# Relative attention: positions' queries from weights of their own, stacked straight from PSUM

### What is the reference?

```python
# per head of 8 numbers, 16 heads, 512 tokens
q = xn @ Wq + bq;  k = xn @ Wk + bk;  v = xn @ Wv + bv
p = sinusoidal_pe(S, D) @ Wp
content = einsum('bihd,bjhd->bhij', q + u_bias, k)
pos = einsum('bihd,jhd->bhij', q + v_bias, p)
pos = _relative_shift(pos)       # pads one column and re-reads the rows: row i takes its neighbour's query beyond the diagonal
attn = softmax((content + pos) * dh ** -0.5)
x = x + gate * (einsum('bhij,bjhd->bihd', attn, v) @ Wo + bo)
```

### Which lines change?

A second pair of weight sets, `wq_own`, is made by GpSimd in the raw-weight buffer once the last raw load is split: the query weights times the factor for the earlier and for the later token. The positions' queries then come from two accumulating products per group, each with its own offset in `hx`. The query weights are scaled by SCALE in place, so that PSUM holds final values up to the bias. ScalarE reads each projection once, multiplied by a mask with a masked bias, and writes the (negated) rounded part; VectorE adds it to the PSUM bank and the bias in one instruction. Group 1's keys and groups 2 and 3 are projected, rounded and stacked at heads 0, 1, 2, 3, 4, 6 and 7. The clock-keeping products ahead of the first scores go from 30 to 3.

```diff
@@ class Prepared, biases
-        pool.tensor_scalar(self.bqu[:], self.braw[:, 0, :], SCALE, None, ALU.mult)
-        pool.tensor_scalar(self.bqv[:], self.braw[:, 1, :], SCALE, None, ALU.mult)
+        pool.tensor_scalar(self.bias[:, 0:2, :], self.braw[:, 0:2, :], SCALE, None, ALU.mult).then_inc(step, 1)
+        pool.tensor_copy(self.bias[:, 2, :], cols[:, 3, :]).then_inc(step, 1)
+        pool.wait_ge(step, 5)
+        pool.tensor_scalar(self.masked[:, 0:2, :], self.bias[:, 0:2, :], self.k["neg_lo_q"], None, ALU.mult)
+        pool.tensor_scalar(self.masked[:, 2, :], self.bias[:, 2, :], self.k["neg_lo_k"], None, ALU.mult)
@@ add_relative_attention
-        query_bank = lambda g: ps[:, (0, 6, 7, 7)[g], :]
+        position_bank = lambda g: ps[:, (6, 6, 7, 7)[g], 0:QX]
+        query_bank = lambda g: ps[:, (0, 7, 7, 7)[g], 0:TQ]
@@ TensorE
             def project_values():
-                pe.wait_ge(query_read, 4)
-                pe.wait_ge(a_summed, 2)
+                pe.wait_ge(a_stacked, 2)
 ...
+            def project_positions(g):
+                if g == 1:
+                    pe.wait_ge(a_stacked, 1)
+                if g >= 2:
+                    pe.wait_ge(k_stacked, g)
+                for i in range(2):
+                    mm = pe.matmul(position_bank(g), wq_own[:, i, g, :], hx[:, 1 - i:1 - i + QX], start=(i == 0), stop=(i == 1), skip_group_check=True)
+                mm.then_inc(position_done, 1)
+
             def project_queries(g):
                 if g >= 2:
-                    pe.wait_ge(key_read, 2 * g)
-                pe.matmul(query_bank(g)[:, 0:QX + 1], wqk[:, 0, g, :], hx[:, 0:QX + 1], start=True, stop=True).then_inc(query_done, 1)
+                    pe.wait_ge(a_stacked, g + 1)
+                if g == 3:
+                    pe.wait_ge(o_normed, 1)
+                pe.matmul(query_bank(g), wqk[:, 0, g, :], hx[:, 1:TQ + 1], start=True, stop=True).then_inc(query_done, 1)
 
             def project_keys(g):
-                if g >= 2:
-                    pe.wait_ge(a_summed, g + 1)
-                    pe.wait_ge(query_read, 2 * (g + 1))
+                if g >= 1:
+                    pe.wait_ge(q_stacked, g + 1)
 ...
+            pe.wait_ge(*start["scaled"])
+            project_positions(0)
             project_queries(0)
+            frequencies(0)
             project_keys(0)
-            keep_clock(pe, k, S(2), 10)
+            keep_clock(pe, k, S(2), 3)
+            diagonal(0)
+            frequencies(1)
+            project_positions(1)
             project_queries(1)
-            frequencies(0)
-            project_keys(1)
-            keep_clock(pe, k, S(2), 6)
-            diagonal(0)
-            pe.wait_ge(q_stacked, 1)
-            keep_clock(pe, k, S(0), 6)
-            frequencies(1)
-            keep_clock(pe, k, S(0), 8)
 ...
-                ahead, keys = 2 + n // 2, n % 2
-                if ahead < NG:
-                    (project_keys if keys else project_queries)(ahead)
+                for at, project, group in ((0, project_keys, 1), (1, project_positions, 2), (2, project_queries, 2), (3, project_keys, 2),
+                                           (4, project_positions, 3), (6, project_queries, 3), (7, project_keys, 3)):
+                    if n == at:
+                        project(group)
@@ ScalarE
-            def read_positions(g):
-                act.wait_ge(query_done, g + 1)
-                wait_past(act, a_summed, g)
-                act.activation(a_part[:], query_bank(g)[:, 0:QX], ACT.Identity, bias=bqv[:, g:g + 1], scale=k["scale_late"]).then_inc(a_read, 1)
+            def round_positions(g):
+                act.wait_ge(position_done, g + 1)
+                wait_past(act, a_stacked, g)
+                act.activation(a_hi[:], position_bank(g), ACT.Identity, bias=masked[:, 1, g:g + 1], scale=k["neg_lo_q"]).then_inc(a_rounded, 1)
 ...
-                act.activation(qs[:], query_bank(g)[:, 1:TQ + 1], ACT.Identity, bias=bqu[:, g:g + 1], scale=SCALE).then_inc(query_read, 1)
-                act.activation(q_hi[:], query_bank(g)[:, 1:TQ + 1], ACT.Identity, bias=bqu[:, g:g + 1], scale=SCALE).then_inc(query_read, 1)
+                act.activation(q_hi[:], query_bank(g), ACT.Identity, bias=masked[:, 0, g:g + 1], scale=k["neg_lo_q"]).then_inc(q_rounded, 1)
 ...
-                act.activation(ks[:], key_bank(g), ACT.Identity, bias=cols[:, 3, g:g + 1], scale=1.0).then_inc(key_read, 1)
-                act.activation(k_hi[:], key_bank(g), ACT.Identity, bias=cols[:, 3, g:g + 1], scale=1.0).then_inc(key_read, 1)
+                act.activation(k_hi[:], key_bank(g), ACT.Identity, bias=masked[:, 2, g:g + 1], scale=k["neg_lo_k"]).then_inc(k_rounded, 1)
-            def round_positions(g):
-                act.wait_ge(a_summed, g + 1)
-                wait_past(act, a_stacked, g)
-                act.copy(a_hi[:], a_sum[:]).then_inc(a_rounded, 1)
@@ VectorE
-            def sum_positions(g):
 ...
-                ve.scalar_tensor_tensor(out=a_sum[:], in0=query_bank(g)[:, 1:QX + 1], scalar=k["scale_early"], in1=a_part[:],
-                                        op0=ALU.mult, op1=ALU.add).then_inc(a_summed, 1)
 ...
-                ve.scalar_tensor_tensor(out=ast[g % 2][:], in0=a_hi[:].bitcast(F32), scalar=k["neg_lo_q"], in1=a_sum[:],
-                                        op0=ALU.mult, op1=ALU.add).then_inc(a_stacked, 1)
+                ve.scalar_tensor_tensor(out=ast[g % 2][:], in0=position_bank(g), scalar=bias[:, 1, g:g + 1], in1=a_hi[:].bitcast(F32),
+                                        op0=ALU.add, op1=ALU.add).then_inc(a_stacked, 1)
 ...
-            sum_positions(1)
             join(0)
             rotate(1)
+            stack_positions(1)
 ...
-                if n == 0:
-                    stack_keys(1)
-                for step, first_n in ((sum_positions, 1), (stack_positions, 2), (stack_queries, 2), (stack_keys, 3)):
-                    ahead, odd = divmod(n - first_n, 2)
-                    if not odd and 0 <= ahead < NG - 2:
-                        step(2 + ahead)
+                for at, stack, group in ((0, stack_keys, 1), (1, stack_positions, 2), (2, stack_queries, 2), (3, stack_keys, 2),
+                                         (4, stack_positions, 3), (6, stack_queries, 3), (7, stack_keys, 3)):
+                    if n == at:
+                        stack(group)
                 if n + 1 < NH:
                     join(n + 1)
@@ GpSimd, after the last raw weights are split
+        wq_own = raw[:, 0, :].rearrange("p (i g n) -> p i g n", i=2, g=NG)
 ...
+                for i, n in enumerate(("scale_early", "scale_late")):
+                    pool.tensor_scalar(wq_own[:, i], wqk[1][:, 0], k[n], None, ALU.mult).then_inc(wq_scaled, 1)
+                pool.wait_ge(wq_scaled, 2)
+                pool.tensor_scalar(wqk[1][:, 0], wqk[1][:, 0], SCALE, None, ALU.mult).then_inc(wq_scaled, 1)
```

More of the change, by code:

```diff
@@ L794, with __init__ @@
 class Prepared:
-    def __init__(self, nc, ctx, cols, gate, xP):
+    def __init__(self, nc, ctx, cols, gate, xP, k):
         sb = lambda n, s, d=F32: ctx.enter_context(nc.sbuf_tensor(f"rel_{n}", s, d))
-        self.cols, self.gate, self.xP = cols, gate, xP
+        self.cols, self.gate, self.xP, self.k = cols, gate, xP, k
         self.diag = [sb(f"diag{i}", [P, NQ, T + REG0[1]]) for i in range(2)]
@@ L802, in __init__ @@
         self.a_pad = [sb(f"apad{h}", [P, QX], F32R) for h in range(HG)]
-        self.bqu, self.bqv, self.braw, self.gbo = sb("bqu", [P, NG]), sb("bqv", [P, NG]), sb("braw", [P, 2, NG]), sb("gbo", [P, 1])
+        self.bias, self.masked, self.braw = (sb(n, [P, 3, NG]) for n in ("bias", "bmask", "braw"))
+        self.gbo = sb("gbo", [P, 1])
         self.bias_step = nc.alloc_semaphore("rel_bst")
@@ L817, in biases, with add_relative_attention @@
         pool.wait_ge(step, 3)
-        pool.tensor_scalar(self.bqu[:], self.braw[:, 0, :], SCALE, None, ALU.mult)
-        pool.tensor_scalar(self.bqv[:], self.braw[:, 1, :], SCALE, None, ALU.mult)
+        pool.tensor_scalar(self.bias[:, 0:2, :], self.braw[:, 0:2, :], SCALE, None, ALU.mult).then_inc(step, 1)
[3 more added lines that the diff above has]
+        pool.tensor_scalar(self.masked[:, 2, :], self.bias[:, 2, :], self.k["neg_lo_k"], None, ALU.mult)
     def add_bias(self, pool):
         pool.tensor_scalar(self.xP[:, 0:TQ], self.xP[:, 0:TQ], self.gbo[:], None, ALU.add)
-def add_relative_attention(nc, ps, xP, hx, vall, wqk, wv, bv, wpst, output, cols, tables, early, k, start, background):
+def add_relative_attention(nc, ps, xP, hx, vall, wqk, wq_own, wv, bv, wpst, output, cols, tables, early, k, start, background):
     NH = NG * HG
@@ L846, in add_relative_attention @@
         TAIL, TAIL2 = ps[:, 7, 0:TQ], ps[:, 7, TQ:2 * TQ]
-        query_bank = lambda g: ps[:, (0, 6, 7, 7)[g], :]
+        position_bank = lambda g: ps[:, (6, 6, 7, 7)[g], 0:QX]
+        query_bank = lambda g: ps[:, (0, 7, 7, 7)[g], 0:TQ]
```

(80 more changed lines are left out.)

### Where does the old version spend its time?

How to read it: one execution, slowest core, us unless ns; L and a number is a source line. 1 busy time by engine, 2 the same in 40 slices (tenths; PEclk the granted TensorE clock), 3 DMA queues, 4 the chain that set the end, 5 groups by cost and what they waited for, 6 DMA issues and landing times. The chain is left out here.

```text
span 274.3 us, 4823 instructions; the slowest of 8 cores (272.5 to 274.3 us)
## 1 busy us (share of the span) xinstructions
PE 250.1 (91%) x1665; PEld 188.1 (69%) x1665; DVE 174.9 (64%) x421; ACT 145.2 (53%) x272; POOL 131.6 (48%) x192
## 2 busy tenths in 40 slices
PE   1698889889999899999978999999999999799996
PEld 1544655556557568878755677789989895599894
DVE  1529573685421689999985695878858562481663
ACT  4530353536483474445633856765647556469910
POOL 9632979678941039980062278547866500000000
PEclk9999999999999999999999999999999999999999
DMA  5484131402200042300010800000000000000000
GB/s 129 153 256 102 24 131 42 153 2 79 86 3 0 0 155 76 97 0 1 2 39 20 307 1 0 1 2 0 2 2 2 0 2 0 2 0 2 1 0 19
DMA packets 6055, 13.02 MB, mean 47 GB/s; under 512 B 1808, under 2 KB 3472, under 8 KB 5904
## 3 DMA queue, kind: packets, MB, share of 16 engines
q1 hardware_dynamic: 6032, 12.72, 15.2%
HBM read 12.59 MB, written 0.13 MB: 46 GB/s over the span
## 5 line engine op out<-in xcount | busy, mean ns | idle before, releaser
L614 ACT ACTIVATE cau_pT<-ps 128x512 f32<-128x512 f32 (+1 forms) x48 | 24.4, 528 | 29.7 <-PE ps L508 29.3
L672 DVE TENSOR_REDUCE cau_negmax<-ps 128x2 f32<-128x256 f32 (+3 forms) x32 | 25.6, 821 | 12.2 <-PE ps L484 12.1
L1186 DVE CUSTOM_DVE_ANT_0 ps<-ps,rel_diag 128x512 f32<-128x512 f32 x32 | 22.3, 700 | 15.4 <-PE ps L900 14.0
L1090 ACT ACTIVATE rel_probs<-ps,rel_negmax 128x512 f32<-128x512 f32 x32 | 21.9, 689 | 11.7 <-DVE rel_negmax L1186 11.1
L1095 ACT COPY rel_pT<-ps 128x512 f32<-128x512 f32 x31 | 18.1, 583 | 11.8 <-PE ps L981 11.8
L1480 PE MATMUL ps<-h_hi,up_hi 128*128 128x512 f32 (+1 forms) x68 | 24.0, 353 | 0.0
L1868 POOL TENSOR_TENSOR up_lo<-raw,up_hi 128x512 fp32r<-128x512 f32 (+1 forms) x18 | 23.1, 1283 | 1.4
L1481 PE MATMUL ps<-h_lo,up_hi 128*128 128x512 f32 (+1 forms) x68 | 23.0, 338 | 0.0
L1482 PE MATMUL ps<-h_hi,up_lo 128*128 128x512 f32 (+1 forms) x68 | 23.0, 338 | 0.0
L981 PE MATMUL ps<-const,rel_probs 128*128 128x128 f32 x128 | 19.2, 274 | 0.1
L67 PE MATMUL ps<-idle 128*128 128x256 bf16 x124 | 17.6, 273 | 1.6 <-DVE ln_modulated L342 1.2
(11 more groups left out here) (303 smaller groups left out, 676.1 us busy)
## 6 DMA issues: line engine op xcount, KB each, us to landing
raw<-in_up SPq DMA_DIRECT2D x8, 512.0 KB, 3.8
down<-in_down SPq DMA_DIRECT2D x1, 2176.0 KB, 9.8
wqk<-in_wqk SPq DMA_DIRECT2D x2, 512.0 KB, 5.7
raw<-in_down SPq DMA_DIRECT2D x2, 512.0 KB, 3.5
wmod<-in_wmod SPq DMA_DIRECT2D x2, 384.0 KB, 5.9
const_own<-in_own SPq DMA_DIRECT2D x1, 522.0 KB, 4.1
raw<-in_pe SPq DMA_DIRECT2D x1, 512.0 KB, 3.6
raw<-in_wp SPq DMA_DIRECT2D x1, 512.0 KB, 4.2
```

The source lines that it names most:

```text
L614: act.activation(pT[:, (g * HG + h) % NPT, kind * T:kind * T + w], exp_bank(n)[:, 0:w], ACT.Exp).then_inc(exp_ready, 1)
L672: ve.tensor_reduce(negmax[:, i, col:col + QW + 1:QW], ps[:, first:first + 2, 0:(i + 1) * P], AX_X, ALU.max, negate=True).then_inc(max_read ...
L1090: act.activation(probs[:, n % 2, i, :], S(i), ACT.Exp, bias=negmax[:, n, i:i + 1], scale=-1.0).then_inc(exp_ready, 1)
L1186: ve.tensor_tensor_reduce(S(i), S(i), diag_of(n, i), -1.0, -NEG, ALU.add, ALU.min, negmax[:, n, i:i + 1]).then_inc(max_ready, 1)
```

### How fast was the old version?

| | us |
|---|---|
| median of 3 runs | 276.37 (276.18 to 277.61) |
| span of the profiled execution, slowest core | 274.3 (cores: 272.5 to 274.3) |
| TensorE busy | 250.1 (91%) |
| VectorE busy | 174.9 (64%) |
| ScalarE busy | 145.2 (53%) |
| GpSimd busy | 131.6 (48%) |
| granted TensorE clock, all cores | 1.000 |

### What was predicted before the run?

TensorE was taken to bound the attention stage; +2.4 us in the loop and -1.0 at the start made +1.4, forecast 277.6 us, range 276.0 to 279.0.

### Faster or slower?

Slower: a run takes 1.4% more time than it did.

The changed kernel takes 280.56 us (median of 5 runs), the kernel before 277.55 us (median of 5; its first three runs gave the 276.37 us above). The ratio is 1.0136, with a 95% interval of 1.0100 to 1.0172: 2.8 to 4.8 us slower. (The few executions of either kernel that took over 290 us are in the medians but not in the ratio.) The forecast of 277.6 us was 3 us too low and its range of 276.0 to 279.0 us did not hold the result.

What follows compares the result with a forecast made beforehand.

Steps and rivals of the forecast that it cites:

- +2.4 us among the heads: Attention loop: +2.0 us for positions' products, +1.0 for group 1's keys, -0.6 for vanished waits.
- What bounds the stage: Attention stage: TensorE bounds it, busy 4.79 of 5.00 us; relieving VectorE (3.87) and ScalarE (3.77) alone buys little.
- The start, -1.0 us: First projection to first scores (8.1 us): the chain loses only the summing step, 1.0 us gained; removed clock-keeping products filled waits.
- Positions in two products of their own: Loop, groups 2 and 3: two 259-column products per group for positions, about 1.0 us more each, +2.0 us.
- The keys of group 1: Their 512-column projection moves from the start into the loop, +1.0 us there.
- The waits of the kernel before for its summed positions: Before the keys of groups 2 and 3: these waits vanish, 0.21 us seen, estimated -0.6 with what they delay.
- the new round trip inside one head: Projection, ScalarE, VectorE's stack ahead of its diagonal join: may add some tenths at group 3's keys; VectorE's relief may offset.
- the term that was set to zero: GpSimd's three scalings of the weights come earlier than the attention stage and should be hidden, costing nothing.
- The strongest way to a faster kernel: VectorE's and ScalarE's reads pace several heads; some 0.5 us back in each of eight, ending near 274.5 us.

### Why was the prediction wrong?

The forecast was +2.4 us among the heads and -1.0 ahead of them, nothing elsewhere. (On the 276.37 us of the kernel before this adds to 277.8 us; the 277.6 us that it named is a little less than its own sum.) Measured, stage by stage: +3.40 among the heads, -0.97 ahead of them, and +1.16 in the other stages.

**What bounds the stage: right.** The forecast took TensorE as the pacing engine and said that relief of ScalarE and VectorE alone buys little. TensorE does pace the heads. With VectorE's stacks moved one head later, leaving out two of the added fp32 products of 258 columns gave back 0.90 us, their whole length. The relief of ScalarE (3.9 us) and VectorE (2.2 us) bought nothing by itself in the heads without a wait: head 2 took 4.81 us before and 4.80 after.

**The start, -1.0 us: right in size.** The stretch from the first projection to the first reduction fell by 0.97 us, from 9.36 to 8.39. How it is made up was not shown: the forecast took it all from the step of summing the positions' queries, which fell away; but with the second product of groups 0 and 1 left out the stretch fell by another 0.90 us, so the added products stood in it with their whole length, and what was removed was worth more than 1.0. The agreement is in part luck.

**The products among the heads: sizes nearly right, and one term too small in the kernel's favour.** Positions in two products of their own, for two groups, were put at +2.0 us; at the measured 0.45 us each the four are 1.8. The keys of group 1, moved in among the heads, were put at +1.0 us; with two short products of 0.31 us in their place the heads' stretch fell by 0.63, so they cost 0.94. The waits of the kernel before for its summed positions were put at -0.6 us; heads 1 and 3, where they stood and where about equal products replace each other, became 0.45 and 0.47 us shorter. With both kinds of new waits mended and all products left in, the heads' stretch is 71.36 us, 1.54 above the 69.82 before. The forecast's +2.4 was thus 0.9 too high for what it counted, and this hid a part of what it left out.

**The step that failed: "the new round trip inside one head ... may add some tenths at the keys of group 3, relief of VectorE may give them back".** The forecast set the two against each other, so its sum has nothing for the waits. They were the largest avoidable cost, 1.86 us (73.22 to 71.36), and nothing gave it back. They have two parts. The first is the round trip. VectorE stacks a projection in the same head in which TensorE makes it, ahead of the next head's diagonal join. It stands idle until ScalarE has rounded (1.36 us at the last keys), and join, reduction, exponential and the next scores come later in a row. Moving the stacks behind the next head's first reduction took 1.4 us off heads 4, 8 and 9, of which 0.91 off head 8 alone. The second is PSUM, for which the forecast had no term: spreading the groups put the positions of group 3 into the bank of the value products of group 0 just ahead of them, and TensorE waited 0.36 us there. With the stacks moved this wait grew to 0.85 us and took back 0.32 of the 1.4, so that the heads' stretch fell by 1.10 us; with the positions of group 3 stacked already in head 4, behind the join, the wait was gone and the stretch fell by another 0.76. Taken from the changed kernel, the bank's part is the 0.43 us by which head 5 ends shorter.

The forecast named the keys of group 3 as the place, and the largest loss was there, in head 8 behind them: 3.59 us before, 4.80 after, 3.89 with the stacks moved. That it is largest there because no other projection follows in that head is an argument from the order; no run tried it.

**Outside the stage: the term that was set to zero.** GpSimd's scalings "should be hidden" was wrong by about 0.3 us in the first experts' stage, as leaving them out showed (43.94 to 43.65 us, 43.41 before). There one of VectorE's fp32 subtractions with two SBUF inputs took 1.12 us beside the first scaling and 0.80 without it; the next ones took 0.69 either way. The layer norm grew by 0.24 us. Some 0.15 of it is TensorE's new wait for the scaled weights ahead of the first projection: its idle time there is 0.30 us before, 0.45 after and 0.30 with scalings and wait left out, although the scalings were long done. For the last 0.1 us there is a reading: GpSimd's longer bias steps push its update of x onto VectorE's normalising pair, as VectorE's and GpSimd's timeline of the changed kernel shows:

```profile
144.38 0.94 POOL L811 TENSOR_SCALAR xP<-xP,rel_gbo 128x256 f32<-128x256 f32 x1
...
144.62 0.78 DVE L335 TENSOR_SCALAR ln_norm<-ln_modulated,ln_moments,ln_rstd 128x128 f32<-128x128 f32 x2
```

and of the kernel before:

```profile
142.89 0.98 POOL L822 TENSOR_SCALAR xP<-xP,rel_gbo 128x256 f32<-128x256 f32 x1
...
143.76 0.60 DVE L350 TENSOR_SCALAR ln_norm<-ln_modulated,ln_moments,ln_rstd 128x128 f32<-128x128 f32 x2
```

The pair takes 0.78 us beside GpSimd's update and 0.60 where that has nearly ended: its first instruction takes 345 ns in both kernels, the second 520 ns against 341, and ends 0.08 us after GpSimd's. This was not tried by a run. The Trainium skill, page "SBUF — State Buffer", section "SBUF: two separate sides", says that GpSimd and VectorE share one pair of ports that one instruction holds at a time while the other is blocked, and names VectorE's operations with two SBUF inputs or in a two-port mode. The trace agrees in part: one subtraction and one normalising instruction are slowed, while others that also ran beside GpSimd's scalings (0.69 us) and its update of x (345 ns) are not. The remaining 0.24 us of the first experts' stage and 0.35 us of the second's (31.54 to 31.89, and 31.90 to 31.93 in every variant) stay open. Together these stretches cost 1.1 us.

**Main cause.** The kernel is 1.36% slower because the heads' stretch grew by 3.40 us: 1.54 us for products that TensorE, the pacing engine, was given in exchange for work on two engines with slack (less the old waits that went), and 1.86 us for waits that the new order made. The start's gain of 0.97 us nearly balances the losses outside the stage, 1.16 us with all rows. With the stacks moved and one of the two position products left out, which gives half of the cores wrong positions, the kernel took 277.14 us, 0.9991 (0.9958 to 1.0024) of the kernel before.

The strongest way to a faster kernel was that the reads of ScalarE and VectorE paced several heads and would give back 0.5 us in each of eight. It held in two: heads 1 and 3, where TensorE had waited for VectorE's summed positions, gave back 0.45 and 0.47 us. Every other one of the first ten heads was as long as before or longer.

### What carries over to other kernels?

Moving work to the pacing engine costs its full length wherever that engine does not wait, however many instructions it saves on engines with slack: 0.45 us per fp32 product of 258 columns here. In a software pipeline, a step that needs a round trip over two other engines belongs one iteration behind its producer in the in-order queue of the consumer; put ahead of work that the next iteration needs, its wait is passed on to every engine (the heads' stretch fell by 1.10 us here, for a move of a few lines). When a group of work is spread over more iterations, or its consumer moved, list what else uses its PSUM banks in the new places: here the move that mended one wait lengthened another from 0.36 to 0.85 us. A mean over a few instructions can hide that one of them alone was slowed; look at them one by one.

### What did the runs show of the hardware?

- An idle engine is not free slack if it idles at the wrong place: VectorE was busy 2.2 us less in all, and yet its queue delayed TensorE.
- An fp32 product of 258 columns costs 0.45 us from start to start, where the rounded-fp32 product of 258 columns of the frequencies (L929, two of them) leaves TensorE after 0.24 us, 0.12 each, both at a granted clock of 1.00. The Trainium skill, page "FP8 and Floating Point Precision", section "TensorE Precision Notes", says that true fp32 takes four passes; the ratio of about 3.8 is close to that.
- ScalarE's single read is not as cheap as one of the two it replaces: with a per-partition scale beside the bias the 128x512 read took 782 ns, against 689 with a constant scale, and the 128x256 read 560 against 470. The Trainium skill, page "ScalarE: Activation LUTs", section "What ACT_TABLE_LOAD costs", gives about 93 ns for each per-partition operand; the differences of 93 and 90 ns agree.
- Costs hide each other: two products worth 0.90 us were worth 0.42 while the engine also waited.
- A wait for something done over 20 us before is not free at the head of TensorE's queue: 0.45 us of idle time ahead of the first projection with it, 0.30 without.
